# Turning token rows with transposing transfers through memory in a transformer layer

### Which function is being tuned?

```python
x = x + attention(layernorm(x))                      # softmax(q k^T / sqrt(128)) v, then @ Wp + bp
h = layernorm(x)
shared = (silu(h @ sg.T) * (h @ su.T)) @ sd.T
scores, idx = top_k(sigmoid(h @ router.T + bias), 2) # scores divided by their sum
routed = sum over the two experts e of score_e * ((silu(h @ gate_e) * (h @ up_e)) @ down_e)
x = x + shared + routed
```

### Which lines change?

Rows are split into their high and low halves before they are turned, side by side in one float16 row (`rows`), which also is what is sent to `xs_dram`. Turning is done by transposing transfers from memory: for the batch, after a store to `x_dram`, and for each quad straight from `xs_dram`. TensorE's transposes, and the copies and the splits that followed them on ScalarE and VectorE, are gone in the quads; in the batches the split stays. The value products go to `o_dram`, one transfer a group, and one transfer each gathers products and sums; the inverses go through `r_dram` and one transfer spreads them. The steps of the batches, above all of the last, are at later slots.

```diff
-    def place_products(g): ...          # 8 transfers a group: sums and o_all, a head at a time
+    def store_products(g):
+        sp.wait_ge(oT_ready, g + 1)
+        sp.dma_start(m.o_dram[g * P:(g + 1) * P, :], oT[g % 2][:, :]).then_inc(o_stored[g % 2], 16)
+    def gather_products(b):
+        for k in range(2):
+            sp.wait_ge(o_stored[k], 16 * PER_BATCH // 2 * (b + 1))
...
+        heads = m.o_dram[b * PER_BATCH * P:(b + 1) * PER_BATCH * P, :].rearrange("(h c) n -> h c n", h=H)
+        sp.dma_start(sums[:, :], heads[:, DH, :]).then_inc(sums_placed, 16)
+        sp.dma_start(o_all[:, :], heads[:, 0:DH, :]).then_inc(o_placed, 16)
     def spread_inverses(b):
         sp.wait_ge(rinv_ready, b + 1)
+        sp.dma_start(m.r_dram[b * P:(b + 1) * P, :], rinv[:, :]).then_inc(r_stored, 16)
+        sp.wait_ge(r_stored, 16 * (b + 1))
...
-        for d in range(DH):
-            sp.dma_start(r_all[d:P:DH, :], rinv[:, :]).then_inc(r_placed, 16)
+        inverses = m.r_dram[b * P:(b + 1) * P, :].rearrange("(h c) n -> h (c n)", h=H)
+        sp.dma_start(r_all[:, :], inverses.unsqueeze(1).to_broadcast([H, DH, N])).then_inc(r_placed, 16)
+    def turn_rows(b):
+        sp.wait_ge(xl_ready, b + 1)
+        sp.dma_start(m.x_dram[b * N:(b + 1) * N, :].rearrange("(t p) d -> p t d", p=P), rows[:, b % HN_RING, :, :]).then_inc(x_stored, 16)
+        sp.wait_ge(x_stored, 16 * (b + 1))
...
+        for k, x in enumerate((xh, xl)):
+            sp.dma_start_transpose(x[:, seg(b, N)], m.x_dram[b * N:(b + 1) * N, k * D:(k + 1) * D]).then_inc(x_turned, 16)
...
                 if q >= X_RING:
-                    sp.wait_ge(xs_T, q - X_RING + 1)
-                sp.dma_start(xs(q)[:, 0:quad.n * D]..., m.xs_dram[quad.part][quad.rows, :]...).then_inc(xs_loaded[q % X_RING], 16)
+                    sp.wait_ge(gate_up, quad_ends[q - X_RING])
+                for k, x in enumerate((xsh, xsl)):
+                    sp.dma_start_transpose(x[:, q % X_RING, 0:quad.n * P], m.xs_dram[quad.part][quad.rows, k * D:(k + 1) * D]).then_inc(xs_loaded[q % X_RING], 16)
...
-STEPS = {"rinv": 0, "mult": 1, "proj": 3, ... "norm": 9, "hn_T": 11, "xl": 12, "logits": 14}
-LAST_STEPS = {"rinv": 0, "mult": 1, "proj": 3, ... "norm": 6, "hn_T": 8, "xl": 9, "logits": 10}
-PART_STEPS = {"sort": 16, ... "send": 28}
-LAST_PART_STEPS = {"sort": 11, ... "send": 19}
+STEPS = {"rinv": 1, "mult": 3, "proj": 4, ... "norm": 10, "split": 12, "logits": 16}
+LAST_STEPS = {"rinv": 2, "mult": 5, "proj": 6, ... "norm": 9, "split": 11, "logits": 15}
+PART_STEPS = {"sort": 18, ... "send": 30}
+LAST_PART_STEPS = {"sort": 16, ... "send": 24}
...
-    def transpose(quad): ...            # PE, 4 transposes; then ACT (xsh) and DVE (xsl)
```

More of the change, by code:

```diff
@@ L128, in __init__ @@
          self.up_w, self.down_w, self.router_w, self.routing_bias, self.out, self.w_dram) = io
-        self.xs_dram = [nc.dram_tensor(f"xs_dram{g}", (n * P, D), F32, kind="Internal").ap() for g, n in enumerate(SLOT_TILES)]
+        self.xs_dram = [nc.dram_tensor(f"xs_dram{g}", (n * P, 2 * D), F16, kind="Internal").ap() for g, n in enumerate(SLOT_TILES)]
         self.ys_dram = [nc.dram_tensor(f"ys_dram{g}", (n * P, D), F32, kind="Internal").ap() for g, n in enumerate(SLOT_TILES)]
+        self.o_dram = nc.dram_tensor("o_dram", (B * H // 4 * P, N), F32, kind="Internal").ap()
+        self.r_dram = nc.dram_tensor("r_dram", (B * P, N // DH), F32, kind="Internal").ap()
+        self.x_dram = nc.dram_tensor("x_dram", (TOK, 2 * D), F16, kind="Internal").ap()
         self.c_dram = nc.dram_tensor("c_dram", (B * H * TB, P), F16, kind="Internal").ap()
@@ L477 @@
 PLACE_LATE = -(-(PV_AT - LOW_AT) // GROUP)
[L478 to L481, removed]
+STEPS = {"rinv": 1, "mult": 3, "proj": 4, "stats": 5, "aggr": 6, "newton0": 7, "newton1": 8, "newton2": 9, "norm": 10, "split": 12, "logits": 16}
+LAST_STEPS = {"rinv": 2, "mult": 5, "proj": 6, "stats": 7, "aggr": 7, "newton0": 8, "newton1": 8, "newton2": 9, "norm": 9, "split": 11, "logits": 15}
+PART_STEPS = {"sort": 18, "count": 26, "weigh": 27, "rank": 28, "place": 29, "expert": 30, "send": 30}
+LAST_PART_STEPS = {"sort": 16, "count": 20, "weigh": 21, "rank": 22, "place": 23, "expert": 24, "send": 24}
 def step_at(name, b):
@@ L491, in part_step_at @@
     b = SPLITS[g][1] // TB - 1
-    return step_at("rinv", b) + (PART_STEPS if b < B - 1 else LAST_PART_STEPS)[name]
+    return step_at("rinv", b) - (STEPS if b < B - 1 else LAST_STEPS)["rinv"] + (PART_STEPS if b < B - 1 else LAST_PART_STEPS)[name]
 def sort_at(k, g):
@@ L528 @@
 T_USES = sorted([(LOW_AT + GROUP * g, "low", g) for g in range(GROUPS)] + [(W_SUM_AT, "w_sum", 0)]
-                + [(step_at(name, b), name, b) for name in ("proj", "hn_T", "logits") for b in range(B)]
+                + [(step_at(name, b), name, b) for name in ("proj", "logits") for b in range(B)]
                 + [(part_step_at(name, g), name, g) for name in ("count", "rank") for g in range(PARTS)])
@@ L573 @@
 UNITS_F = len(units)
[L574 to L577, removed]
+quad_ends = [max(u + 1 for u, unit in enumerate(units) if unit.quad is quad) for quad in quads]
+LAST_TURN = next(q for q in range(X_RING, len(quads)) if FFN_AT + quad_ends[q - X_RING] >= step_at("split", B - 1))
 SLOTS = FFN_AT + UNITS_F + LATE + 2
@@ L646, in body @@
     Q_BANK, M_BANK, S_BANK, O_BANK, T_BANK = 0, (1, 2), (3, 4, 5), 6, 7
-    GB, UB, XB, YB = (0, 1), (2, 3), 4, (5, 6)
+    GB, UB, YB = (0, 1), (2, 3), (5, 6)
     bank_t = m.psum[T_BANK]
@@ L677, in body @@
     wraw = [x[:, LATE_X:TOK].bitcast(F32) for x in (xh, xl)]
-    hn = sb("hn", [P, HN_RING, TB, D], F32)
+    hn = sb("hn", [P, TB, D], F32)
+    rows = sb("rows", [P, HN_RING, TB, 2 * D], F16)
     onT = sb("onT", [P, N], F32)
-    hst = sb("hst", [P, N], F32)
     bn = sb("bn2", [P, TB, 6], F32)
@@ L706, in body @@
     half = X_RING * N
-    xsh, xsl = (m.ah[:, k * half:(k + 1) * half].rearrange("p (r n) -> p r n", n=N) for k in range(2))
+    xsh, xsl = (w[:, :, :].rearrange("p h d -> p (h d)").rearrange("p (r n) -> p r n", n=N) for w in (m.mh, m.ml))
     sg, gu = (m.al[:, k * half:(k + 1) * half].bitcast(F32).rearrange("p (r n) -> p r n", n=N) for k in range(2))
@@ L710, in body @@
     yst = ql[:, 0:2 * X_RING, :].rearrange("p r n -> p (r n)").bitcast(F32).rearrange("p (r n) -> p r n", n=N)
-    xs_halves = [w[:, :, :].rearrange("p h d -> p (h d)").bitcast(F32).rearrange("p (r n) -> p r n", n=N) for w in (m.mh, m.ml)]
-    def xs(q):
-        return xs_halves[q % X_RING // 2][:, q % 2, :]
     def yg(t):
@@ L723, in body @@
              "zero_filled", "w_max_ready", "w_sq_ready", "w_chain", "scales_ready", "wh_ready", "wl_ready",
-             "t_filled", "t_taken", "r_placed", "rinv_ready", "on_ready", "bn_chain", "post_chain", "rstd_ready", "hn_ready", "xh_ready", "ex_ready", "xl_ready",
+             "t_filled", "t_taken", "r_placed", "rinv_ready", "on_ready", "bn_chain", "post_chain", "rstd_ready", "hn_ready", "xh_ready", "ex_ready", "xl_ready", "x_turned", "x_stored", "o_placed", "sums_placed", "r_stored",
              "sort_chain", "picked_ready", "place_ready", "experts_known",
              "gate_up", "silu_ready", "gu_ready", "guh_ready", "gul_ready", "y_done", "y_taken", "yst_ready",
-             "xs_T", "xsh_ready", "xsl_ready", "half_added", "out_ready", "out_stored")
+             "half_added", "out_ready", "out_stored")
     (q_done, qh_ready, ql_ready, max_scored, max_ready, low_stored, low_placed,
@@ L730, in body @@
      zero_filled, w_max_ready, w_sq_ready, w_chain, scales_ready, wh_ready, wl_ready,
-     t_filled, t_taken, r_placed, rinv_ready, on_ready, bn_chain, post_chain, rstd_ready, hn_ready, xh_ready, ex_ready, xl_ready,
+     t_filled, t_taken, r_placed, rinv_ready, on_ready, bn_chain, post_chain, rstd_ready, hn_ready, xh_ready, ex_ready, xl_ready, x_turned, x_stored, o_placed, sums_placed, r_stored,
      sort_chain, picked_ready, place_ready, experts_known,
      gate_up, silu_ready, gu_ready, guh_ready, gul_ready, y_done, y_taken, yst_ready,
-     xs_T, xsh_ready, xsl_ready, half_added, out_ready, out_stored) = (sem(n) for n in names)
-    o_placed = [sem(f"o_placed{k}") for k in range(2)]
-    sums_placed = [sem(f"sums_placed{k}") for k in range(2)]
+     half_added, out_ready, out_stored) = (sem(n) for n in names)
+    o_stored = [sem(f"o_stored{k}") for k in range(2)]
     w_loaded = [sem(f"w_loaded{k}") for k in range(2)]
@@ L760, in _ @@
             PER_BATCH = H // GROUP
-            def place_products(g):
-                b, r = divmod(g, PER_BATCH)
+            def store_products(g):
                 sp.wait_ge(oT_ready, g + 1)
-                if b >= 1 and r == 0:
+                sp.dma_start(m.o_dram[g * P:(g + 1) * P, :], oT[g % 2][:, :]).then_inc(o_stored[g % 2], 16)
+            def gather_products(b):
+                for k in range(2):
+                    sp.wait_ge(o_stored[k], 16 * PER_BATCH // 2 * (b + 1))
+                if b >= 1:
```

(85 more changed lines are left out.)

### Where does the old version spend its time?

How to read it: one execution, slowest core, us unless ns; L and a number is a source line. 1 busy time by engine, 2 the same in 40 slices (tenths; PEclk the granted TensorE clock), 3 DMA queues, 4 the chain that set the end, 5 groups by cost and what they waited for, 6 DMA issues and landing times.

```text
span 768.2 us, 16944 instructions
## 1 busy us (share of the span) xinstructions
PE 677.4 (88%) x5564; PEld 418.2 (54%) x5564; DVE 575.8 (75%) x1979; ACT 472.9 (62%) x832; POOL 285.8 (37%) x477
## 2 busy tenths in 40 slices
PE   6466799999999999999999889999988779999984
PEld 6462355445455555455455444445545767989743
DVE  3896677778877877777868978776834759789876
ACT  3341177666666776677676656667676576777742
POOL 3004022222322322323322236684344411777763
PEclk9785599999999999999999999999998999999998
DMA  8001034432201011011001001110112423465333
GB/s 228 27 0 43 1 93 113 116 98 57 81 14 32 9 27 21 25 29 21 26 6 42 7 26 34 50 37 29 21 37 72 138 68 114 149 187 148 102 89 100
DMA packets 83156, 48.32 MB, mean 63 GB/s; under 512 B 19912, under 2 KB 79968, under 8 KB 83072
## 3 DMA queue, kind: packets, MB, share of 16 engines
q1 hardware_dynamic: 51232, 24.95, 12.6%
q10 hardware_dynamic: 27744, 13.90, 6.5%
q0 software_dynamic: 4096, 8.40, 3.6%
HBM read 22.44 MB, written 20.32 MB: 56 GB/s over the span
## 4 chain that ended last, share of the span: by engine, by line
PE 45%; DVE 25%; issue 7%; ACT 6%; SPq 4%; POOL 3%; DMA 3%; DVEq 0%; POOLq 0%; ACTq 0%
DVE junk L1247 11%; PE bank L935 8%; PE bank L903 5%; PE bank L919 4%; PE bank L920 4%; PE bank L921 4%; DVE ql L1226 3%; SPq L779 3%; PE bank L1017 3%; PE bank L1018 3%; PE bank L1019 3%; ACT qh L1133 2%; PE bank L890 2%; PE bank L892 2%; PE bank L891 2%
## 5 line engine op out<-in xcount | busy, mean ns | idle before, releaser
L1247 DVE CUSTOM_DVE_ANT_0 junk<-bank,causal 128x512 bf16<-128x512 f32 (+3 forms) x512 | 222.9, 483 | 63.2 <-PE bank L903 63.0
L1150 ACT ACTIVATE p_sb<-bank,inv_scale 128x512 f32<-128x512 f32 (+1 forms) x384 | 221.7, 614 | 48.2 <-PE bank L921 42.0
L839 POOL TENSOR_SCALAR_AFFINE_SELECT p_sb<-p_sb 128x384 f32<-128x384 f32 x128 | 67.4, 527 | 309.1 <-ACT p_sb L1150 308.8
L903 PE MATMUL bank<-ah,qh 128*128 128x512 f16 (+3 forms) x512 | 136.8, 312 | 27.5 <-DVE low L1247 25.9
L920 PE MATMUL bank<-ql,ah 128*128 128x512 f16 (+3 forms) x512 | 154.0, 301 | 0.0
L921 PE MATMUL bank<-qh,al 128*128 128x512 f16 (+3 forms) x512 | 153.4, 300 | 0.0
L919 PE MATMUL bank<-qh,ah 128*128 128x512 f16 (+3 forms) x512 | 147.9, 302 | 0.4 <-ACT p_sb L1150 0.4
L1133 ACT ACTIVATE qh<-bank 128x512 f16<-128x512 f32 x128 | 76.4, 597 | 79.8 <-PE bank L892 78.2
L1226 DVE TENSOR_TENSOR ql<-bank,qh 128x512 f16<-128x512 f32 x128 | 88.1, 688 | 45.3 <-ACT qh L1133 44.1
L903 PEld LDWEIGHTS bank<-ah,qh 128*128 128x128 f16 x512 | 51.3, 100 | 88.8 <-DVE low L1247 51.9
L865 POOL DMA_INDIRECT xs_dram<-hn,place x64 | 63.5, 993 | 49.0 <-DVE place L1381 31.9
(11 more groups left out here) (228 smaller groups left out, 1235.5 us busy)
## 6 DMA issues: line engine op xcount, KB each, us to landing
ys_dram<-ql ACTq DMA_DIRECT2D x25, 256.0 KB
xs_dram<-causal ACTq DMA_DIRECT2D x7, 832.0 KB, 4.6
mh<-xs_dram SPq DMA_DIRECT2D x14, 256.0 KB, 2.8
ml<-xs_dram SPq DMA_DIRECT2D x11, 256.0 KB, 3.6
wst<-in_Wkqv SPq DMA_DIRECT2D x8, 264.0 KB, 4.7
x_sb<-in_x SPq DMA_DIRECT2D x8, 256.0 KB, 5.7
sums<-oT SPq DMA_DIRECT2D x128, 2.0 KB
o_all<-oT SPq DMA_DIRECT2D x128, 16.0 KB
```

Source lines behind the costliest of these rows:

```text
L903: last = nc.tensor.matmul(m.psum[M_BANK[n % 2]][:, at:at + w], qh[:, u % RING, i * P:(i + 1) * P], m.ah[:, seg(b, N, w)], start=True, stop ...
L1150: nc.scalar.activation(p_sb[v % P_RING][:, S_AT[k]:S_AT[k] + S_WIDTH[k]], m.psum[S_BANK[k]][:, 0:S_WIDTH[k]], ACT.Exp, scale=m.inv_scale[: ...
L1247: last = nc.vector.tensor_tensor_reduce(out=junk[:, (3 * u + k) % 2, at:at + w], in0=m.psum[M_BANK[(3 * u + k) % 2]][:, at:at + w], in1=m. ...
```

### What were the times without the change?

| | |
|---|---|
| time, median of three (lowest to highest) | 765.7 us (762.08 to 767.43) |
| profiled execution, its time | 770.0 us |
| its span | 768.2 us |
| mean granted TensorE clock | 0.953 |
| TensorE busy | 677.4 us (88%) |
| VectorE busy | 575.8 us (75%) |
| ScalarE busy | 472.9 us (62%) |
| GpSimd busy | 285.8 us (37%) |
| hardware queues of SyncE and ScalarE, share of 16 engines | 12.6% and 6.5% |
| indirect transfers of GpSimd, share of 16 engines | 3.6% |

### Did it help?

Change in run time: +1.8%.

The changed kernel took 779.7 us (median of ten runs, 774.64 to 782.45), the kernel before 766.1 us in the same runs: a ratio of 1.0177, with a 95% interval of 1.0146 to 1.0208. It is slower by 1.8%.

A forecast was written before the change was run, and what follows sets the result against it. The prediction took TensorE to bound the kernel in the routed feed-forward. Its terms: 766 - 12 (quad transposes) - 5 (batch transposes) - 5 (last batch's wait) = 744 us, with a range of 722 to 787 us.

The forecast's parts named there:

- come later, when the data is there: Last batch of attention: its steps at later slots find their data ready, part of the 5 us counted for its shrinking wait.
- 5 us for the missing transposes of the batches: Attention: four float32 transposes fewer per batch, 1.1 us for each of eight batches, of which 5 us in all counted.
- 12 us for the transposes of the quads: Routed feed-forward: 17 us of quad transposes leave TensorE, of which 12 us counted as gain.
- 5 us for the last batch's wait: Last batch: its 10.8 us wait for the spread inverses shrinks; TensorE stands for part of it, 5 us counted.
- a bounding TensorE as the only bound: Routed feed-forward, 650 to 710 us: TensorE busy 30.00 and 29.75 of 30 us, so it bounds the kernel there.
- The rival named for a slower end: Routed quads: slow transposing loads, 28 quads lose 45 us against 22 gained, ending near 789 us; chance of slower 0.25.

### Why was the prediction wrong?

It said 744 us; the kernel took 779.7 us.

**The main cause was not in the sum.** The prediction took the later slots of the steps as a help: the steps "come later, when the data is there". For the last batch it looked at a transfer, and for the seven others it did not look at all. But a step's place counts against its reader's. The product on GpSimd moved by two slots and the projection on TensorE by one, so that the two slots between them became one. GpSimd does its instructions in order, and those of a slot begin with masks that wait for that slot's exponentials, which wait for TensorE's scores. With one slot between, TensorE waits for its own last slot to pass through two other engines. In the changed kernel it waited for the product in all eight batches (in the last one GpSimd was at its sends and not at masks), 14.5 us against 6.8 us in six before, and behind four of these gaps the granted clock was 0.57 to 0.63 over 4 us; it was 1.00 over the attention stage with the gaps away. With the product put one slot earlier and nothing else changed the kernel took 757.4 us, 22.3 us less, and was faster than before by 1.0% (interval 0.7 to 1.4%). With the product put one slot later in the kernel before, which has none of the new transfers, it took 783.5 us, 17.7 us more. So the one-slot spacing is the cause of the slowdown, shown from both sides.

**The attention's gain was there, and under-sized.** The prediction counted 5 us for the missing transposes of the batches. With the product put one slot earlier, attention took 473.2 us against 484.3, a gain of 11.1 us; the one-slot spacing turned it into a loss of 11.6 (495.9 us). Of the 11.1 us, TensorE's busy time is 7.1 (457.06 to 449.95 us) and its idle time 4.0. The gain holds the packing and spreading of the products by few transfers too; the parts were not run apart.

**The feed-forward's gain was made and given back.** The prediction counted 12 us for the transposes of the quads and 5 us for the last batch's wait. TensorE's work there did fall by 11.1 us (161.2 to 150.1), and after 40 of the 69 units, where the last part of the routed experts begins, the changed kernel was 14.6 us ahead of the kernel before, counted from the first Silu. The term of 5 us was too large for the wait that it named: TensorE's own wait for the last batch's product fell only from 2.8 to 1.5 us, and that product started no earlier (20.8 us after the first Silu, 20.4 before). Yet the stage took 188.8 us against 189.2.

The step that failed was that it took a bounding TensorE as the only bound. GpSimd issues its indirect transfers mostly at 1.25 to 1.28 us each, nearly without a break: 16 sends of the last part and 64 fetches. These 80 took 108.4 us from the first start to the last in the changed kernel and 108.7 before; the first started 70 us after the first Silu in both, and both ended 10.4 us after the last start. The change had set the sorting and the sends five slots later, so TensorE's lead of 14.6 us did not bring the first send forward. The lead went in waits behind that queue: with the sends among the first fetches, 15.1 us passed from one unit to the next where the last part begins (2.4 before), TensorE waiting 11.7 us for the part's first loads and VectorE 12.1 us for the first fetched rows. With the sends ahead of the fetches and the adding up later that step was 8.0 us, but VectorE then waited 12.8 us for fetched rows further on, and the end came no earlier. With 32 fetches left out the step was 7.1 us, and the kernel with the product one slot earlier fell by 11.4 us, the kernel before by 5.6. So a good part of the gain hid behind GpSimd's queue. That the first send would start earlier at its old slot is argued and not run, and what of the step of 7 to 8 us is due to the later sends and what to the transposing loads stays open.

**The rival named for a slower end did not come.** It was that a pair of transposing loads takes 6 us where a quad has 4.4. The traces show 1.26 us for the issue of each, 2.5 us a pair, less than a quad's time. TensorE waited for such loads twice, 13.8 us in all: 2.1 us once in the routed part, and the 11.7 us where the last part begins and its loads could be issued only behind the last send.

### What carries over to other kernels?

In a software pipeline with slots, look at the distance in slots between a producer and its reader before looking at durations: when steps are moved, list each pair with its distance before and after, and what the producer's engine must do first in its own slot. A pair one slot apart, on engines that wait for each other inside the slot, made TensorE wait here in every batch, for a product of 1.26 us. And when work is taken off the engine that bounds a stage, look for the next engine that issues without a break (in the profile, small gaps of "issue" between its instructions), for what lets its first transfer start, and for who reads what it makes.

### What did the runs show of the hardware that was not expected?

- A transposing load of up to 512 rows of 128 float16 (128 KB) held SyncE's queue for 1.26 us (median of 56), where the plain load of a quad, up to 256 KB, held it for 0.36 us: for the same quad 2.5 us in place of 0.36. The Trainium skill, page "Advanced Engine Details and Errata", section "X-Bar Transpose (TRN2)", says that transposing transfers are as fast as regular ones. What the issue costs is not in that sentence, and here the issue was longer; the rate of the data itself was not measured.
- A gap of 1.69 us of TensorE, which had run at full clock up to it, cost more than the gap: 8 matmuls behind it took 1.94 us in place of 1.05, with a granted clock of 0.58 over 4 us. The clock fell so behind four of the seven gaps of 1.06 to 2.19 us in the attention stage; over the stage TensorE was busy 9.7 us longer than without the gaps, for as many matmuls.
